# Attention over four batches with exact float32 products: the next batch's inputs made in small parts over fourteen heads

## The chip, the cores and the metric

The kernel runs on one core of one Trainium2 chip. The metric is device time in microseconds of the whole kernel, lower is better. TensorE is called PE, its weight loads PEld; VectorE is DVE, ScalarE ACT, GpSimd POOL; SyncE's DMA queue is SPq.

## The reference

Two layers over x of 4 batches x 512 tokens x 512. First cross attention with 16 heads, then a top-2 expert layer. Only the first is touched.

```python
q_hk  = (layernorm(x) @ Wq.T)                      # 512 x 128 of each head
q_big = rope(einsum('bshk,hkq->bshq', q_hk, w_kc_q))   # 384 wide
kv_r  = rope(kv_c)                                  # 1601 x 128, of each batch
q_r   = einsum('bshq,hqr->bhsr', q_big, W_qr)       # 64 wide
k_r   = einsum('bld,hdr->bhlr', kv_r, W_kr)
attn  = softmax(einsum('bhsr,bhlr->bhsl', q_r, k_r))
ctx_c = einsum('bhsl,bld->bhsd', attn, kv_r)
x     = x + concat(ctx_c @ w_kc_kv.T) @ Wo.T
```

## The kernel before

Every operand of a product is held as a high and a low half in a fast float format, and a product is three matmuls (high x high, high x low, low x high) into one bank: `split_product`. ACT makes the high half of a result (`hi`, a copy), DVE or POOL the low (`low`, a subtraction). Transposes are matmuls against the identity.

The work is a sequence of 64 heads, numbered n = 0 to 63; batch b = n // 16, h = n % 16. Each engine has its own `head(at)` with the order written out by hand; semaphores tie them together. In head n the engines make, side by side:

- the scores of four row tiles t = 0..3 in four chunks c of 402 columns (`scores`, L512), maxima and shift (DVE), exponentials (ACT, `exps`), the transposes of the exponentials in four groups through two turn banks (`turned(t, g)`, L531, high by ACT and low by DVE), and the weighted sum of values in two halves of three products each (`context`, L554);
- the query chain of head n + 1 in `item_bank`: `chain_a` (needs `xnT`, the transposed normed tokens), `chain_b` in three parts, each multiplied by DVE and summed by POOL (`rope`), and `chain_c`;
- the output of head n - 1 (`project`, `add_output`), and for n <= 16 a product of two weights (`fold_output`);
- keys: two heads share them. A pair's keys for the next pair are made in four chunks, two a head (`keys_between`), also through `item_bank`, from `kvT`, the transposed rotated inputs. SP places each chunk with four DMAs (`place_keys`), which wait for its low half.

At a batch's end the next batch's inputs are needed: `xnT` for chain_a of the next head 0, `kvT` for its keys, `kvl` (values, high and low) for its sums. `first_in` is head 14, `last_in` head 15. In head 14 SP loads x and the rotation table (`load_tokens`, `load_table`) over scratch that the heads share; DVE does statistics and norm; POOL (`rope_keys_crossed`, `rope_keys_sums`) and DVE (`rope_keys_straight`) rotate the keys' inputs, which lie in `kv_r` since head 2; PE transposes the eight groups through the turn banks (`turn_next`), six in head 14 and two in head 15; head 15 makes four chunks of the first pair's keys (`keys_ahead`), and head 0 of the next batch makes `kvl` and only then starts its sums:

```python
                if here:
                    if late:
                        pe.wait_ge(kv_lo, at.b + 1)
                        context(n, 0, 0)
                    context(n, 0, 1)
```

## Time and profile before

| | us |
|---|---|
| median of 3 runs (range) | 2486.92 (2484.32 to 2487.6) |
| profiled execution, its own time | 2489.5 |
| its span | 2487.8 |
| PE / DVE / ACT / POOL busy in the span | 2318.9 / 2033.7 / 1660.3 / 924.0 |

How to read the rows. A stretch: its bounds from:to in us from the span's start, its length, then busy us of each engine with its count of instructions, the granted PE clock (1.00 is the full 2.4 GHz, 0.50 is 1.2 GHz), the DMA engines' share and GB/s; a row "sum" adds stretches. A wait: engine, tile and line that waited, what for, us in total, times, longest. Order of time: start us, us, engine, line, operation, tile written <- tiles read, shapes, xcount, and in brackets how long the engine was idle before and what released it. Tile rows: ns min/median/max, first and last start in us. A DMA row ends with KB each and median us from issue to landing.

The bounds of the head stretches are the starts of ACT's copy `qk_hi<-item_bank`, one in each head, right behind chain_a, about a quarter into it.

### The profile page before, as it was taken

The page shows a single profiled execution, that of the slowest core. Times are in us where ns is not written, and L with a number is a line of the kernel's source. Part 1 is how long each engine was busy: PE and PEld are TensorE (multiplying, and loading weights), DVE is VectorE, ACT ScalarE, POOL GpSimd, SP SyncE. Part 2 cuts the span into 40 slices and gives each one's busy share as a digit, 9 for nine tenths or more (in the row PEclk, how much of TensorE's full clock was granted, in tenths as well). Part 3 has the DMA queues.
Part 4 walks back from the last instruction along what each step waited for, and adds up shares of the span by engine and source line. Part 5 has one row for each costly group of instructions (what it writes and reads, how often), then busy time and mean ns, then how long its engine had stood idle before and what let it go on. Part 6 is the DMA issues. An engine that isn't in the chain of part 4 may idle for free. (4 is left out here: it accounts for less than half of the span.)

```text
span 2487.8 us, 42484 instructions
## 1 busy us (share of the span) xinstructions
PE 2318.9 (93%) x14504; PEld 2081.0 (84%) x14504; DVE 2033.7 (82%) x4014; ACT 1660.3 (67%) x4293; POOL 924.0 (37%) x827
## 2 busy tenths in 40 slices
PE   4999999989999999989999999899999999758976
PEld 3898999878999999878999999789999999657754
DVE  5888888888888888988888898888888888654445
ACT  3777777766677777767777777667777777543333
POOL 1333333343333333443333333333333333033443
PEclk8999999999999999999999999999999999958988
DMA  3222222222222222212222222223222221444766
GB/s 116 60 73 67 66 65 62 67 64 65 84 69 56 56 56 56 80 47 85 68 56 56 56 56 56 62 60 86 55 55 55 56 56 38 184 169 155 243 195 211
DMA packets 119916, 206.70 MB, mean 83 GB/s; under 512 B 16596, under 2 KB 63064, under 8 KB 117656
## 3 DMA queue, kind: packets, MB, share of 16 engines
q1 hardware_dynamic: 113448, 181.16, 25.5%
q0 software_dynamic: 5680, 18.62, 2.6%
q10 hardware_dynamic: 576, 4.19, 0.4%
q8 instruction: 121, 1.98, 0.4%
q14 instruction: 91, 0.75, 0.1%
HBM read 121.86 MB, written 31.20 MB: 62 GB/s over the span
## 5 line engine op out<-in xcount | busy, mean ns | idle before, releaser
L782 ACT ACTIVATE eT_hi<-turn_bank 128x512 fp32r<-128x512 f32 (+1 forms) x1024 | 493.1, 516 | 489.2 <-PE turn_bank L544 482.1
L1148 DVE TENSOR_REDUCE mx<-score_bank 128x1 f32<-128x402 f32 (+1 forms) x1024 | 562.2, 567 | 110.4 <-PE score_bank L529 104.4
L1003 DVE TENSOR_TENSOR eT_lo<-turn_bank,eT_hi 128x512 fp32r<-128x512 f32 (+1 forms) x1024 | 570.8, 583 | 59.9 <-ACT eT_hi L782 49.3
L885 ACT ACTIVATE e<-score_bank,nmax 128x402 f32<-128x402 f32 (+1 forms) x1024 | 593.7, 596 | 8.4 <-DVE nmax L1153 3.5
L544 PE MATMUL turn_bank<-ident,e 128*128 128x128 f32 (+1 forms) x3328 | 486.2, 274 | 23.1 <-DVE eT_lo L1003 16.7
L544 PEld LDWEIGHTS turn_bank<-ident,e 128*128 128x128 f32 (+1 forms) x3328 | 401.6, 141 | 57.5 <-issue 16.9
L369 POOL TENSOR_TENSOR straight<-straight,turned_q 128x512 f32<-128x512 f32 x189 | 241.9, 1294 | 488.6 <-DVE turned_q L1013 476.2
L528 PE MATMUL score_bank<-kr,qc_hi 128*128 128x402 f32 (+1 forms) x1024 | 388.7, 380 | 11.1 <-ACT e L885 5.7
L529 PE MATMUL score_bank<-kr,qc_lo 128*128 128x402 f32 (+1 forms) x1024 | 355.2, 347 | 0.0
L347 POOL TENSOR_TENSOR qr_lo<-straight,qr_hi 128x512 fp32r<-128x512 f32 x191 | 246.4, 1305 | 8.8 <-ACT qr_hi L782 8.8
L347 POOL TENSOR_TENSOR wr_lo<-wr_in,wr_hi 128x384 fp32r<-128x384 f32 x64 | 64.7, 1011 | 477.6 <-ACT wr_hi L782 477.6
L528 PEld LDWEIGHTS score_bank<-kr,qc_hi 128*128 128x128 f32 x1024 | 194.3, 190 | 56.7 <-ACT e L885 32.9
L565 PE MATMUL ctx_bank<-eT_hi,kvl_lo 128*128 128x256 f32 (+1 forms) x1664 | 230.8, 288 | 0.0
L565 PE MATMUL ctx_bank<-eT_hi,kvl_hi 128*128 128x256 f32 (+1 forms) x1664 | 227.1, 286 | 1.5 <-DVE eT_lo L1003 1.5
L565 PE MATMUL ctx_bank<-eT_lo,kvl_hi 128*128 128x256 f32 (+1 forms) x1664 | 225.0, 285 | 0.0
L565 PEld LDWEIGHTS ctx_bank<-eT_lo,kvl_hi 128*128 128x128 f32 (+1 forms) x1664 | 211.5, 188 | 11.1
L565 PEld LDWEIGHTS ctx_bank<-eT_hi,kvl_hi 128*128 128x128 f32 (+1 forms) x1664 | 212.9, 190 | 2.4 <-DVE eT_lo L1003 1.7
L885 ACT ACTIVATION_READ_ACCUMULATOR e<-score_bank,nmax 128x1 f32 x1024 | 210.3, 205 | 0.0
L565 PEld LDWEIGHTS ctx_bank<-eT_hi,kvl_lo 128*128 128x128 f32 (+1 forms) x1664 | 207.2, 189 | 0.0
L529 PEld LDWEIGHTS score_bank<-kr,qc_lo 128*128 128x128 f32 x1024 | 195.6, 191 | 11.7 <-issue 3.8
L1077 DVE SCALAR_TENSOR_TENSOR x<-turn_bank,recip,x 128x512 f32<-128x512 f32 x256 | 180.8, 746 | 20.6 <-PE turn_bank L435 16.3
L347 POOL TENSOR_TENSOR wo_lo<-wo_in,wo_hi 128x512 fp32r<-128x512 f32 x64 | 83.2, 1300 | 293.6 <-ACT wo_hi L782 293.6
(221 smaller groups left out, 4214.8 us busy)
## 6 DMA issues: line engine op xcount, KB each, us to landing
kr<-new_keys_hi SPq DMA_DIRECT2D x186, 100.5 KB, 2.2
kr<-new_keys_lo SPq DMA_DIRECT2D x186, 100.5 KB, 2.2
wr_in<-in_w_first SPq DMA_DIRECT2D x64, 288.0 KB, 2.8
wq_in<-in_w_first SPq DMA_DIRECT2D x64, 256.0 KB, 2.6
wo_in<-wo_scratch SPq DMA_DIRECT2D x48, 256.0 KB, 2.6
h_scratch<-h SPq DMA_DIRECT2D x39, 256.0 KB, 3.1
early_ew<-in_expert_w SPq DMA_DIRECT2D x8, 1024.0 KB, 12.1
kr<-new_keys_hi SPq DMA_DIRECT2D x62, 99.0 KB, 2.2
```

Source lines behind the costliest of these rows:

```text
L347: return nc.gpsimd.tensor_tensor(out, full, f32(high), ALU.subtract)
L369: nc.gpsimd.tensor_tensor(straight[:, m, :], straight[:, m, :], turned_q[:, m % 2, :], ALU.add).then_inc(rope_sum, 1)
L528: nc.tensor.matmul(score_bank[:, c, 0:width], q[0], k, start=True, stop=False)
L529: nc.tensor.matmul(score_bank[:, c, 0:width], q[1], k, start=False, stop=True).then_inc(scores_ready, 1)
L544: mm = nc.tensor.transpose(turn_bank[g % 2][0:rows, i, :], e32[:, lt * P:lt * P + rows], ident[:])
L565: mm = nc.tensor.matmul(out, kvl[kp][0:rows, lt, :], eT[half][ep][0:rows, lt, :], start=(part == 0 and lt == 0), stop=(part == 2 and lt == ...
L782: return nc.scalar.activation(out, in_, ACT.Copy)
L885: nc.scalar.activation(e32[:, lo:lo + width], score_bank[:, c, 0:width], ACT.Exp, bias=nmax[:, at.p, t:t + 1], accum_out=sums[:, at.p, t, ...
L1003: return nc.vector.tensor_tensor(out, full, f32(high), ALU.subtract)
L1077: nc.vector.scalar_tensor_tensor(x1[:, j, :], out, recip[:, p, j:j + 1], x1[:, j, :], ALU.mult, ALU.add).then_inc(op_done, 1)
L1148: nc.vector.tensor_reduce(mx[:, c:c + 1], score_bank[:, c, 0:CHUNKS[c][2]], AX.X, ALU.max).then_inc(max_part, 1)
```

## The change

Nothing of a batch's values is changed; where and when its inputs are made is.

- The statistics of the next batch's x are taken in heads 0 and 1 (`measure_next`, root by ACT in head 1). Then heads 2 to 13 make 12 parts in a small tile `next_in`: parts 0 to 3 are a quarter of x each, normed by DVE, transposed by PE, high by ACT, low by DVE. Parts 4 to 11 are four groups of the keys' inputs (4, 4, 4 and 1 tiles), two heads each: the first rotates them wholly on POOL and makes the values' halves (high by ACT, low by POOL), the second transposes them and makes the halves.
- Each part's halves, in `ahead`, are stored to device memory at the end of SP's order for the head, and the next part's load is issued behind.
- The transposes go to `item_bank`, behind score(1,1), between chain_a and chain_b.
- At the border SP fetches the halves: `kvT` at the start of head 14 (two loads of 0.8 MB), `xnT` after chain_a of head 14 (two of 1 MB), `kvl` in head 0 (its high half after score(2,0), its low one after the last sum of head 15; 0.8 MB each).
- Key chunks: one late in head 14 and three in head 15, in place of four in head 15. In head 0 the sums stand where they do in any head.
- Batch 0 is prepared as before the first head.

```diff
+
+        self.part = self.h - 2 if self.next_batch is not None and 2 <= self.h < 2 + PARTS else None
+        self.then = self.h - 1 if self.next_batch is not None and 1 <= self.h <= PARTS else None
+        self.measures = self.next_batch is not None and self.h < 2
+
+
+    def turns(self):
+        if self.part is None or self.part >= ST and (self.part - ST) % 2 == 0:
+            return None
+        return self.part if self.part < ST else ST + (self.part - ST) // 2
 
...
+            def load_for_statistics(b, i):
+                if i == 0:
+                    for t, place_of in enumerate((flat(next_in[:]), others[0][:], others[1][:])):
+                        sp.dma_start(place_of, x[b, t * P:(t + 1) * P]).then_inc(x_in, 16)
+                else:
+                    sp.wait_ge(stat_made, b * 4 + 3)
+                    sp.dma_start(flat(next_in[:]), x[b, 3 * P:4 * P]).then_inc(x_in, 16)
+
+            def load_part(b, u):
+                if u == 0:
+                    sp.wait_ge(stat_made, b * 4 + 4)
+                if u < ST:
+                    sp.dma_start(flat(next_in[:]), x[b, u * P:(u + 1) * P]).then_inc(x_in, 16)
+                elif (u - ST) % 2 == 0:
+                    g = (u - ST) // 2
+                    tiles = GROUPS[g]
+                    t0, k = tiles[0], len(tiles)
+                    if g < 3:
+                        sp.dma_start(next_in[:], kv[b, t0 * P:(t0 + k) * P].rearrange("(t p) c -> p t c", p=P)).then_inc(kv_loaded, 16)
+                    else:
+                        sp.dma_start(next_in[0:LR, 0, :], kv[b, t0 * P:L]).then_inc(kv_loaded, 16)
+
+                    sp.wait_ge(part_stored, ((b - 1) * PARTS + u) * 32)
+                    sp.dma_start(next_trig[:, :, 0:k, :], rope_k[:, :, t0:t0 + k, :]).then_inc(rotary_in, 16)
+
+            def store_part(b, u):
+                if u < ST:
+                    sp.wait_ge(pro_lo, b * 8 + u + 1)
+                    places = [d[:, :, u * P:(u + 1) * P] for d in xnT_dram[b]]
+                    k = KD
+                else:
+                    g = (u - ST) // 2
+                    t0, k = GROUPS[g][0], len(GROUPS[g])
+                    if (u - ST) % 2 == 0:
+                        sp.wait_ge(kv_lo, 1 + (b - 1) * 4 + g + 1)
+                        places = [d[:, t0:t0 + k, :] for d in kvl_dram[b]]
+                    else:
+                        sp.wait_ge(pro_lo, b * 8 + 4 + g + 1)
+                        places = [d[:, t0 * P:(t0 + k) * P].rearrange("p (k c) -> p k c", c=P) for d in kvT_dram[b]]
+                sp.dma_start(places[0], f32(ahead[0][:, 0:k, :])).then_inc(part_stored, 16)
+                sp.dma_start(places[1], f32(ahead[1][:, 0:k, :])).then_inc(part_stored, 16)
...
                 if at.first_in:
 
-                    sp.wait_ge(exp_done, n * 16)
-                    sp.wait_ge(a_placed, at.made * 32)
-                    sp.wait_ge(b_placed, at.made * 32)
-                    load_tokens(at.next_batch)
-                    load_table()
+                    sp.wait_ge(part_stored, nb * PARTS * 32)
+                    sp.wait_ge(kr_ready, nb * 32)
+                    for half in (0, 1):
+                        sp.dma_start(f32(kvT[half][:]), kvT_dram[nb, half, :, 0:LK]).then_inc(kvT_in, 16)
                 if at.pairs_on:
                     between(0)
...
                     load_query(n + 2)
+                if at.first_in:
+
+                    sp.wait_ge(qa_ready, n + 2)
+                    for half in (0, 1):
+                        sp.dma_start(f32(xnT[half][:]), xnT_dram[nb, half]).then_inc(xnT_in, 16)
                 if at.last_in:
-                    ahead(2)
...
+                if at.h == 0 and 0 < n < B * H:
+
+                    sp.wait_ge(scores_ready, n * 16 + 9)
+                    sp.dma_start(f32(kvl[0][:]), kvl_dram[at.b, 0]).then_inc(kvT_in, 16)
+                    sp.wait_ge(pv_done, n * 2)
+                    sp.dma_start(f32(kvl[1][:]), kvl_dram[at.b, 1]).then_inc(xnT_in, 16)
...
+                if at.first_in:
+                    first(0)
                 if at.last_in:
-                    ahead(3)
-                if at.h == 2 and at.b + 1 < B:
-                    sp.wait_ge(kv_lo, at.b + 1)
-                    load_values(at.b + 1)
-
-            load_tokens(0)
+                    first(3)
+                if at.part is not None:
+                    store_part(nb, at.part)
+                if at.then is not None:
+                    load_part(nb, at.then)
+                if at.h == 0 and nb is not None:
+                    load_for_statistics(nb, 1)
+                if at.h == H - 1 and at.b + 2 < B:
+                    load_for_statistics(at.b + 2, 0)
+
...
+            def rotate_part(b, g):
+                k, made = len(GROUPS[g]), (b - 1) * 4 + g
+                trig = lambda which, lo, hi: (next_trig[:, which, 0:k, lo:hi].rearrange("p t (f o) -> p t f o", o=1)
+                                              .broadcast_to([P, k, hi - lo, 2]))
+                a, t = next_in[:, 0:k, :], next_t[:, 0:k, :]
+                pool.wait_ge(kv_loaded, 32 + (made + 1) * 16)
+                pool.wait_ge(rotary_in, 16 + (made + 1) * 16)
+                nc.gpsimd.tensor_tensor(two(t[:, :, 0:hc]), two(a[:, :, hc:C]), trig(1, 0, fc), ALU.mult).then_inc(kv_mult, 1)
+                nc.gpsimd.tensor_tensor(two(t[:, :, hc:C]), two(a[:, :, 0:hc]), trig(1, fc, hc), ALU.mult).then_inc(kv_mult, 1)
+                pool.wait_ge(kv_mult, 3 + made * 3 + 2)
+                nc.gpsimd.tensor_tensor(two(a), two(a), trig(0, 0, hc), ALU.mult).then_inc(kv_mult, 1)
+                pool.wait_ge(kv_mult, 3 + made * 3 + 3)
+                nc.gpsimd.tensor_tensor(a[:, :, 0:hc], a[:, :, 0:hc], t[:, :, 0:hc], ALU.subtract).then_inc(kv_roped, 1)
+                nc.gpsimd.tensor_tensor(a[:, :, hc:C], a[:, :, hc:C], t[:, :, hc:C], ALU.add).then_inc(kv_roped, 1)
+
+            def values_low_part(b, g):
+                k, made = len(GROUPS[g]), (b - 1) * 4 + g
+                pool.wait_ge(kv_hi, 1 + made + 1)
+                low(ahead[1][:, 0:k, :], next_in[:, 0:k, :], ahead[0][:, 0:k, :]).then_inc(kv_lo, 1)
...
             def keys_ahead(at, c):
-                n = at.n + 1
-                pe.wait_ge(pro_lo, at.next_batch * 8 + (c + 5))
+                n = at.next_batch * H
                 if c == 0:
+                    pe.wait_ge(kvT_in, at.next_batch * 48 - 16)
                     pe.wait_ge(wk_lo, n + 1)
-                elif c == 1:
-                    pe.wait_ge(kr_lo, n * 2 + 1)
+                    pe.wait_ge(rope_mult, n * 3)
                 elif c == 2:
                     pe.wait_ge(qa_lo, n + 1)
-                else:
+                elif c == 3:
                     pe.wait_ge(rope_mult, n * 3 + 3)
                 lo, width, _ = CHUNKS[c]
                 split_product(item_bank[:, 0:width], [w[:] for w in wk[0]],
                               [k[:, lo:lo + width] for k in kvT], True, True).then_inc(kr_ready, 1)
 
...
+            def turn_part(n, b, g):
+                pe.wait_ge(qa_lo, n + 2)
+                if g < 4:
+                    pe.wait_ge(xn_ready, b * 4 + g + 1)
+                else:
+                    pe.wait_ge(kv_roped, 2 + ((b - 1) * 4 + g - 3) * 2)
+                for i in range(KD if g < 4 else len(GROUPS[g - 4])):
+                    mm = nc.tensor.transpose(item_bank[:, i * P:(i + 1) * P], next_in[:, i, :], ident[:])
+                mm.then_inc(pro_turned, 1)
+
+            def part_taken(b, g):
                 pe.wait_ge(pro_lo, b * 8 + g + 1)
...
                 if at.last_in:
-                    keys_ahead(at, 0)
+                    keys_ahead(at, 1)
                 score(0, 1)
...
                 if before:
+                    if at.h == 1 and at.b > 0:
+                        pe.wait_ge(xnT_in, at.b * 48)
                     context(n - 1, 0, 2)
-                if at.last_in:
-                    keys_ahead(at, 1)
                 score(0, 3)
                 turned_before(2)
                 turned_before(3)
-                if at.last_in:
-                    turn_next(nb, 6, n - 1, 3)
...
                 turned(0, 1)
                 score(1, 1)
+                if part is not None:
+                    turn_part(n, nb, part)
                 if before:
                     context(n - 1, 1, 0, n == 1)
...
                         keys_ahead_taken(at, 2)
+                    if part is not None:
+                        part_taken(nb, part)
                     chain_b(n + 1, 0)
                 if before:
                     context(n - 1, 1, 1)
-                if at.first_in:
-                    turn_next(nb, 0, n, 0)
...
                 if at.pairs_on:
                     keys_between(at, 1)
+                if at.first_in:
+                    keys_ahead(at, 0)
                 if at.last_in:
                     keys_ahead(at, 3)
...
                 turned(2, 1)
-                if here and not late:
+                if here:
+                    if at.h == 0 and n > 0:
+                        pe.wait_ge(kvT_in, at.b * 48)
                     context(n, 0, 0, n == 0)
...
-                if at.first_in:
-                    turn_next(nb, 4, n, 2)
                 if here:
-                    if late:
-                        pe.wait_ge(kv_lo, at.b + 1)
-                        context(n, 0, 0)
                     context(n, 0, 1)
...
+            def norm_root(b, out, var):
+                act.wait_ge(var_ready, b * 5 + 5)
+                nc.scalar.activation(out[:], var[:], ACT.Sqrt).then_inc(root_ready, 1)
+
+            def part_hi(b, g):
                 act.wait_ge(pro_turned, b * 8 + (g + 1))
+                u = g if g < 4 else 2 * g - 3
+                if (b - 1) * PARTS + u > 0:
+                    act.wait_ge(part_stored, ((b - 1) * PARTS + u) * 32)
+                k = KD if g < 4 else len(GROUPS[g - 4])
+                hi(ahead[0][:, 0:k, :].rearrange("p k c -> p (k c)"), item_bank[:, 0:k * P]).then_inc(pro_hi, 1)
+
...
+            def values_hi_part(b, g):
+                k, made = len(GROUPS[g]), (b - 1) * 4 + g
+                act.wait_ge(kv_roped, 2 + (made + 1) * 2)
+                hi(ahead[0][:, 0:k, :], next_in[:, 0:k, :]).then_inc(kv_hi, 1)
+
...
+                if at.turns() is not None:
+                    part_hi(nb, at.turns())
                 if at.last_in:
                     keys_ahead_hi(at, 2)
...
+                if at.measures and at.h == 1:
+                    norm_root(nb, next_std, next_var)
                 turned(0, 2)
                 turned(0, 3)
-                if at.first_in:
-                    norm_root(nb)
                 exps(1)
-                if at.first_in:
-                    inputs_hi(nb, 0)
-                    inputs_hi(nb, 1)
...
                 turned(1, 3)
-                if at.first_in:
-                    inputs_hi(nb, 2)
-                    inputs_hi(nb, 3)
+                if at.part is not None and at.turns() is None:
+                    values_hi_part(nb, (at.part - ST) // 2)
                 if after:
                     chain_hi(n + 1, 0)
                 exps(2)
...
                 turned_before(2)
                 turned_before(3)
-                if at.last_in:
-                    inputs_low(nb, 6)
-                    inputs_low(nb, 7)
+                if at.part is not None and at.part < ST:
+                    norm_part(nb, at.part)
+                if at.measures:
+                    measure_next(nb, at.h)
                 if before and at.fold:
                     copy_o(n - 1)
-                if at.first_in:
-                    norm_stats(nb)
                 maximum(1, 0)
...
                 turned(0, 0)
                 turned(0, 1)
+                if at.turns() is not None:
+                    part_low(nb, at.turns())
                 maximum(1, 1)
                 maximum(1, 2)
                 maximum(1, 3)
```

In POOL's head, `rotate_part` stands behind the low of `wo` and `values_low_part` last. The new functions of DVE, `measure_next`, `norm_part` and `part_low`, hold the old instructions on smaller tiles.

## Rows read from the trace of the kernel before

**Rows 1.** the page's first part: busy time of each engine over the span.
```profile
PE 2318.9 (93%) x14504; PEld 2081.0 (84%) x14504; DVE 2033.7 (82%) x4014; ACT 1660.3 (67%) x4293; POOL 924.0 (37%) x827
```

**Rows 2.** stretches, summed: six later heads, four heads of batch 0, three borders.
```profile
sum 187.48, PE 187.48 PEld 172.74 DVE 168.49 ACT 140.55 POOL 72.78; mean PE 31.25 PEld 28.79 DVE 28.08 ACT 23.43 POOL 12.13
...
sum 129.26, PE 129.26 PEld 116.68 DVE 114.68 ACT 94.16 POOL 48.51; mean PE 32.31 PEld 29.17 DVE 28.67 ACT 23.54 POOL 12.13
...
sum 459.50, PE 417.45 PEld 369.78 DVE 382.11 ACT 306.62 POOL 169.57; mean PE 139.15 PEld 123.26 DVE 127.37 ACT 102.21 POOL 56.52
```

**Rows 3.** the four intervals of the second border, from head to head.
```profile
1014.67:1045.40 30.73, 30.73 (x206) 28.24 (x205) 28.43 (x57) 22.90 (x65) 10.56 (x9) 1.00 0.34 101
1045.40:1093.86 48.46, 38.90 (x238) 32.98 (x237) 39.59 (x79) 30.26 (x76) 21.01 (x17) 0.96 0.15 39
1093.86:1126.70 32.84, 32.18 (x212) 29.48 (x211) 28.75 (x57) 23.85 (x67) 12.13 (x11) 1.00 0.27 66
1126.70:1163.15 36.45, 32.92 (x209) 29.98 (x208) 30.09 (x57) 24.89 (x67) 12.92 (x11) 0.95 0.25 66
```

**Rows 4.** waits inside the first border's long interval.
```profile
POOL kv_r L392 <- DVE kv_r L1115: 12.4, 1, 12.4
...
PE turn_bank L544 <- DVE xnT_lo L1003: 2.3, 1, 2.3
```

**Rows 5.** one steady head of the later batches in order of time.
```profile
827.14 1.04 PE L544 MATMUL turn_bank<-ident,e 128*128 128x128 f32 x8
827.34 0.58 DVE L1148 TENSOR_REDUCE mx<-score_bank 128x1 f32<-128x402 f32 x1 [1.72 <-PE score_bank L529]
...
827.83 0.68 DVE L1003 TENSOR_TENSOR qk_lo<-item_bank,qk_hi 128x512 fp32r<-128x512 f32 x1
...
828.38 1.72 PE L565 MATMUL ctx_bank<-eT_hi,kvl_hi 128*128 128x256 f32 x13
...
831.30 0.76 ACT L782 ACTIVATE eT_hi<-turn_bank 128x512 fp32r<-128x512 f32 x2 [1.98 <-PE turn_bank L544]
...
831.96 0.59 ACT L885 ACTIVATE e<-score_bank,nmax 128x402 f32<-128x402 f32 x1
...
833.47 0.34 PE L528 MATMUL score_bank<-kr,qc_hi 128*128 128x402 f32 x1
...
837.29 2.54 POOL L369 TENSOR_TENSOR straight<-straight,turned_q 128x512 f32<-128x512 f32 x2 [7.76 <-DVE turned_q L1013]
...
838.99 0.62 ACT L782 ACTIVATE qr_hi<-straight 128x512 fp32r<-128x512 f32 x1
...
839.66 0.60 ACT L885 ACTIVATE e<-score_bank,nmax 128x402 f32<-128x402 f32 x1
...
841.56 0.45 PE L528 MATMUL score_bank<-kr,qc_hi 128*128 128x402 f32 x1
...
843.74 0.48 PE L565 MATMUL ctx_bank<-eT_hi,kvl_hi 128*128 128x256 f32 x2
```

**Rows 6.** input work at the borders: by tile, in order of time, and DMA landings.
```profile
L387 POOL TENSOR_TENSOR kv_t<-kv_r,trig_k x3: 1779/1780/1790, 514.6 to 1570.2; 128x832 f32<-128x832 f32 x3
...
L392 POOL TENSOR_TENSOR kv_r<-kv_r,kv_t x3: 1942/1963/1970, 533.2 to 1588.0; 128x832 f32<-128x832 f32 x3
...
L1097 DVE TENSOR_SCALAR x_next<-x_next,mv,rstd x16: 530/540/1511, 9.9 to 1579.6; 128x512 f32<-128x512 f32 x16
...
514.67 2.46 DVE L1084 BATCH_NORM_STATS2 stats<-x_next 128x6 f32<-128x512 f32 x4
...
520.58 0.76 ACT L782 ACTIVATE eT_hi<-turn_bank 128x512 fp32r<-128x512 f32 x2 [3.99 <-PE turn_bank L544]
521.36 1.28 ACT L852 ACT_TABLE_LOAD   x1
...
522.88 1.28 ACT L885 ACT_TABLE_LOAD   x1
...
x_next<-in_x SPq DMA_DIRECT2D x4, 1024.0 KB, 5.5
```

255 lines of the change are left out of this document (117 added, 138 removed).

## The prediction

> **What bounds the kernel.** I read the page's totals first, then stretches between fixed points of the heads, then waits inside a border, then one steady head in order of time. TensorE has work for 2318.9 us of a 2487.8 us span [rows 1]. Cutting the attention at the same instruction of each head (the ScalarE copy that makes `qk_hi`) gives 31.25 us for a head of the later batches (187.48 / 6) and 32.31 us for one of the first batch (129.26 / 4), with PE busy in all of it [rows 2]. So a steady head is TensorE's own work, and anything that stays off PE and off what PE waits for is free there.
>
> The borders are not like that. The three stretches from head 13 of one batch to head 1 of the next are four heads each and take 459.50 us together, with PE at 417.45 [rows 2]. Steady heads in their place would be 4 x 32.31 + 8 x 31.25 = 379.2 us. The border excess is therefore **80.3 us**, some 27 a border, and it is all that this change can win. Cut by head, one border shows where it lies: 48.46 us for the interval that ends in head 15, 32.84 and 36.45 for the next two; the one ahead of them is 30.73, a head with one chunk of keys fewer, so a chunk is worth 0.52 [rows 3]. Inside the long interval POOL's rotation waits 12.4 us for VectorE, and PE waits in turn for VectorE's lows in the turn banks [rows 4]. The granted clock of these three intervals is 0.96, 1.00 and 0.95 where a steady head has 1.00; it falls after PE has been idle, and what that costs is inside the 80.3.
>
> **What the change removes.** All of the input work in heads 14 to 0: loading and norm, rotation by POOL and VectorE, 29 transposes with their highs and lows, the high and low of the values, and the waits of both turn banks on them. It comes back as parts in heads 2 to 13 and as reloads at the border. Eight chunks of keys stand in the four intervals before and after (one late in head 14, three in head 15 now), so that work is neutral. My sum is then 80.3 less what the new parts put on PE.
>
> **Eight turned parts a batch.** Each is four transposes (one in the last), put behind score(1,1). Eight transposes take 1.04 us in a steady head, 0.13 each [rows 5], so 29 take 3.8 us, wholly on PE. They wait for `qa_lo`: PE is at that place at 828.38 while the low runs from 827.83 to 828.51, so some 0.2 us is lost each time, 1.6 a batch. Next, ScalarE's high (0.60) and VectorE's low (0.68, as for `qk_lo`) are added ahead of the maxima of tile 1. What waits behind that low are three maxima, the shift, the exponentials of tile 1 and so score(2,0). But ScalarE then idles 1.98 us for PE's transposes, which come later by the same 0.7 us as PE does, so VectorE's 0.68 runs beside it. chain_b's wait for the low is covered by context and scores that lie between (828.38 to 831.1). I take 3.8 + 1.6 = **5.4 us a batch**. Below: 3.8, the wait absorbed by a later one. Above: the whole trip on PE, 0.52 + 0.60 + 0.68 = 1.8 each, 14.4.
>
> **Four rotated parts a batch.** POOL gets two crossed products, a straight one and two sums of a quarter to a third of the old size: from 1.78 and 1.97 us for 832 columns [rows 6], 0.55 and 0.61 for 256, and 1.27 for the straight 512 (half of its x2 row), 3.6 us together. It stands behind `wo_lo`; from there POOL idles 7.76 us, until it is wanted at 837.29 [rows 5]. Hidden with some 4 us over; if it were not, both query sums behind it, and then chain_c, would wait. The low of the values goes behind POOL's last work of the head: hidden. The high of the values does cost: ScalarE makes it between turned(1,3) and the first query high, and in that stretch it has no idle left: the query high runs from 838.99 to 839.61 and the exponential from 839.66, and the scores of tile 3 keep step with the exponentials, 841.56 being the one that comes late [rows 5]. Another 0.62 us (that of a 512-column high) moves PE by nearly as much: 3 x 0.56 + 0.27 for the last = **2.0 us a batch**; between 0 and 2.2.
>
> **Norm and statistics.** The norm of a quarter is 0.54 us and stands in VectorE's 1.72 us wait for score(1,0) [rows 5, 6]: nothing; one such instruction took 1.51, still within it. The three statistics of head 0 (3/4 of 2.46, so 1.85 us) pass that gap by 0.1; one more with the aggregates in head 1 is about 1.5. I take 0.1, with 2 as the upper bound, were all of it behind other work. Square root: two table loads of 1.28 us move into head 1. The first and the root fit ScalarE's 1.98 us idle; the second delays exponentials from 831.96, so that chunk 0 is ready about 833.9 where PE asks at 833.47: **0.5 us**, from 0 to 2.8 (both loads and the root on the path).
>
> The Trainium skill has a harder figure for this (ScalarE: Activation LUTs, What ACT_TABLE_LOAD costs): a drain of about 1.38 us goes with each load. By it the gain would come out some 7 us smaller. The trace does not agree: the copy ahead of a load ends at 521.34, the load runs from 521.36 and the second load from 522.88, with the root between them [rows 6].
>
> **The border itself.** The chunk of keys in head 15 that stands between chain_a and chain_b stays. The interval with it takes 32.84, which is 31.25 + 0.52 for one more chunk + 1.07: I keep **1.0 us a batch** of waiting on `item_bank` (0 to 1.6). The reloads: a 1 MB load lands 5.5 us after issue [rows 6]. The keys' inputs (1.6 MB, by that rate 9 us) are issued at head 14's start and wanted in its last third, so some 20 us on. The x inputs (2 MB, 11 us) are issued behind chain_a of head 14 and wanted a head later; weights queued behind them are wanted in the next head too. The tightest is the values' high half (0.8 MB, 4.6 us), issued once score(2,0) of head 0 is done (833.5 in the head shown) and wanted by context(n,0,0) at 843.74 [rows 5]: 10 us for 5. All are hidden, so they cost nothing; without that cover each would cost its late time, on an idle PE. On SP's queue the part's stores and the next loads stand last in a head, behind the second key placement; queued behind them is the first key placement of the next head, which waits for work of that head anyway.
>
> **Sum.** A batch pays 5.4 + 2.0 + 0.1 + 0.5 + 1.0 = 9.0 us, three pay 27. Gain 80.3 - 27 = 53. The profiled execution took 2489.5 us (2487.8 of span and 1.7 around it), 2.6 above the median of 2486.9; 2489.5 - 53 = 2436, and by the median's level **2434 us**. With all lower bounds the parts cost 3 x 3.8 = 11 us: 2418. With all upper ones 14.4 + 2.2 + 2 + 2.8 + 1.6 = 23 a batch: 2475. The likeliest case by itself: 2422 to 2446.
>
> **Rivals.**
> - *The turned part is serial (0.12).* In a steady head PE, ScalarE and VectorE lie close, and VectorE gets 1.2 us more in heads 2 to 5. For it: VectorE's only larger idle is the 1.72 and PE never rests. Against it: the two idles above. Price 14.4 in place of 5.4, 9 x 3 = 27 us: 2461.
> - *A reload is late (0.07).* For it: 4.5 MB in about 35 us, with stores and weights on the same queue. Against it: the landing times. If the values come 5 us late, and PE's clock falls after it as at the old borders, that is 6 to 7 us each: 2454.
> - *A table load costs twice its row (0.03).* Some mechanism at the switch (a drain) shows only in a busy head. Twice 1.28 more a batch, less what the idle takes, 2.3 x 3: 2441. The page named above gives this case its reason.
> - *Slower (0.05).* SP is held at the end of each head (by POOL's values' low or by the landing of the stores), the first key placement of the next head comes late, then the copy of the next chunk, and PE waits for `item_bank`. 36 heads have a part, so it decides from 53 / 36 = 1.5 us a head. A wait beyond the cover of 3 us each, 108 us, gives 2542. Against it: the keys placed are read a head or two later, and a 256 KB store is small beside the 1 MB of [rows 6].
> - *No gain that can be told (0.02).* The border keeps its excess because something else, not the inputs, holds it: 2487. Against it: the waits name the inputs' tiles.
>
> **Numbers.** Likeliest 0.71. About 0.2% (5 us) is what a measurement here tells from no change. Faster: 0.71 + 0.12 + 0.07 + 0.03 = 0.93; same 0.02; slower 0.05. The range 2419 to 2458 leaves out the last two cases and half of the serial one and holds the rest.
>
> **What would show it.** The four intervals from head 13 to head 1 should come to about 126 us (130 in the first batch) with PE at clock 1.0 and no wait of POOL on the rotation. Heads with a turned part should be 31.9 to 32.0, with a rotated one 31.8, head 1 longer by 0.5. VectorE's wait for score(1,0) should shrink in heads 2 to 5. I am wrong if part heads are over 33 us, if PE waits for `kvT_in` or `xnT_in` at a border, or if POOL's first query sum starts after VectorE's products by more than 1 us.

## The result, and the profile after

The changed kernel takes 2429.23 us (median of 4 runs, 2427.32 to 2433.45), the one before beside it 2487.24 (4 runs): a ratio of 0.9774, 95% interval 0.9759 to 0.9789. The forecast was 2434 us, range 2419 to 2458. The profiled execution of the changed kernel took 2433.45 us, with a span of 2431.7, so the two profiled executions are 56.05 us apart.

Totals of the page, and its row of the granted PE clock over 40 slices:

```profile
PE 2300.6 (95%) x14504; PEld 2066.3 (85%) x14504; DVE 2021.9 (83%) x4004; ACT 1660.3 (68%) x4302; POOL 952.8 (39%) x887
...
PEclk8999999999999999999999999999999999858988
```

PE's 14504 instructions are as many as in [rows 1] and take 18.3 us less. The gain is at the borders, 36.6 us there by the sums below, and part of it comes back in the heads with parts. The row of the clock says nothing of the borders: nine stands for 90% or more, [rows 3] has 0.95 and 0.96, and the kernel before has the same nines from the second slice to the end of the attention. The windows below show them.

The three borders, each four intervals from head 13 of one batch to head 1 of the next, summed as in [rows 2]:

```profile
sum 382.94, PE 380.84 PEld 347.24 DVE 346.16 ACT 281.67 POOL 145.67; mean PE 126.95 PEld 115.75 DVE 115.39 ACT 93.89 POOL 48.56
```

Their length falls from 459.50 to 382.94, by 76.6 us, and PE is busy in 380.84 of it: its idle time there fell from 42 us to 2. The single borders are 130.54, 126.19 and 126.21, where I had written 130 for the first batch and 126 for the later ones. The four intervals of the second border, as in [rows 3]:

```profile
1000.07:1031.10 31.03, 31.00 (x207) 28.23 (x206) 27.74 (x56) 23.07 (x65) 12.14 (x11) 1.00 0.32 100
1031.10:1062.32 31.22, 31.22 (x209) 28.79 (x208) 28.08 (x56) 23.43 (x65) 12.14 (x11) 1.00 0.37 123
1062.32:1095.02 32.70, 32.04 (x212) 29.36 (x211) 30.16 (x60) 23.80 (x66) 12.13 (x11) 1.00 0.34 90
1095.02:1126.26 31.24, 31.24 (x209) 28.83 (x208) 29.54 (x63) 23.43 (x66) 12.15 (x11) 1.00 0.46 139
```

The 48.46 us interval of [rows 3] has become 31.22, a steady head. The clock is 1.00 in all four. The third, which begins in head 15, keeps 32.70: the chunk of keys between chain_a and chain_b. The last, which begins in head 0, holds the reload of the values' high half and takes 31.24, no more than a steady head.

What is given back lies in heads 1 to 13. One interval of each kind: the one that begins in head 1 (root), then a turned part, a rotated one, a turned one:

```profile
1126.26:1158.46 32.20, 31.71 (x209) 28.77 (x208) 28.79 (x58) 26.20 (x68) 12.12 (x11) 1.00 0.36 108
1254.25:1286.16 31.91, 31.88 (x213) 29.11 (x212) 28.68 (x57) 24.02 (x66) 12.12 (x11) 1.00 0.34 88
1286.16:1317.73 31.57, 31.57 (x209) 28.69 (x208) 28.26 (x56) 23.84 (x66) 17.31 (x17) 1.00 0.25 72
1317.73:1349.69 31.96, 31.93 (x213) 29.18 (x212) 28.73 (x57) 24.02 (x67) 12.14 (x11) 1.00 0.32 87
```

They are 0.95, 0.66, 0.32 and 0.71 above 31.25. Between the same points of head 1 and of head 62, the last that has this copy, the two kernels take 2003.32 and 1946.39 us: 56.9 less = 76.6 won at the borders, less 19.7 for roots and parts. About 1.3 us went the other way behind that point, which is mostly the expert layer (390.8 against 392.1). That need not be an effect of the change: over the changed kernel and the twelve runs below this stretch is anywhere from 385.4 to 392.1 us, with the same code.

The reloads are told by two views. DMA landings (KB each, median us from issue), and, in order of time at the third border, the issue of the values' high half and the first context that reads it:

```profile
xnT_lo<-xnT_scratch SPq DMA_DIRECT2D x3, 1024.0 KB, 7.6
kvl_hi<-kvl_scratch SPq DMA_DIRECT2D x3, 832.0 KB, 4.5
...
kvT_lo<-kvT_scratch SPq DMA_DIRECT2D x3, 801.0 KB, 5.8
```

```profile
1609.90 0.33 SPq L385 DMA_DIRECT2D kvl_hi<-kvl_scratch  x1
...
1619.60 1.81 PE L664 MATMUL ctx_bank<-eT_hi,kvl_hi 128*128 128x256 f32 x13
```

Issued at 1609.90, with a median of 4.5 us to landing, it is read at 1619.60: the cover is 9.7 us where the forecast had 10.

### The profile page after: what moved, and what is told of

Its sections match the earlier page's. It is cut to its first block and busy times, and to the rows that moved or that the text cites. A ratio compares the mean times of both kernels' runs of the same rounds, so it can differ in the third digit from the quotient of the medians.

```text
span 2431.7 us, 42697 instructions
## 1 busy us (share of the span) xinstructions
PE 2300.6 (95%) x14504; PEld 2066.3 (85%) x14504; DVE 2021.9 (83%) x4004; ACT 1660.3 (68%) x4302; POOL 952.8 (39%) x887
## 3 DMA queue, kind: packets, MB, share of 16 engines
q8 instruction: 121, 1.98, 0.4%
## 5 line engine op out<-in xcount | busy, mean ns | idle before, releaser
L627 PE MATMUL score_bank<-kr,qc_hi 128*128 128x402 f32 (+1 forms) x1024 | 389.5, 380 | 10.5 <-ACT e L984 5.1
```

The costliest lines, as they stand in the source:

```text
L627: nc.tensor.matmul(score_bank[:, c, 0:width], q[0], k, start=True, stop=False)
```

## The experiments

Effects are read from intervals between the same fixed points of the profiles, against the changed kernel's. Runs 1 to 11 are one execution each, so whole times tell little: beside runs 9 to 12 the kernel before alone spread from 2478.99 to 2493.81 us over nine executions. The runs stood on three chips, runs 1 to 4 (the kernel before beside them: 2482.64), 5 to 8 (2483.12) and 9 to 12 (2482.21), and whole times compare only within a group.

**1. Without the root.** ACT copies the variance in place of taking its root, so both table loads go too.

```diff
                 if at.measures and at.h == 1:
-                    norm_root(nb, next_std, next_var)
+                    act.wait_ge(var_ready, nb * 5 + 5)
+                    hi(next_std[:], next_var[:]).then_inc(root_ready, 1)
```

> The changed kernel with ScalarE's square root of the next batch's variances replaced by a copy of them (the root is left out, so both table loads go). In the changed kernel the interval that follows head 1 is 0.95 us over a steady head in each of three batches, where 0.5 was forecast. Theory A (table loads): the second load delays the exponentials of tile 1; without it the interval falls to 31.25 us (32.3 in the first batch), 2.9 us in all. Rival B (statistics on VectorE): the extra statistics and aggregates in head 1 cost about half of it; then the interval stays at 31.6 to 31.8.

Measured: 2425.26 us. The interval that begins in head 1, in the same batch as above:

```profile
1124.82:1156.03 31.21, 31.21 (x209) 28.77 (x208) 28.68 (x58) 23.48 (x67) 12.13 (x11) 1.00 0.36 111
```

It is 1.0 us shorter in each batch (32.27 in the first, 31.22 and 31.21 then). The root and its loads cost 1.0, all of what that interval has over a steady one, and the statistics cost nothing.

**2. The values' high later.** It moves behind the exponentials of tile 2, between turned(2,2) and turned(2,3).

```diff
                 turned(1, 3)
-                if at.part is not None and at.turns() is None:
-                    values_hi_part(nb, (at.part - ST) // 2)
...
                 turned(2, 2)
+                if at.part is not None and at.turns() is None:
+                    values_hi_part(nb, (at.part - ST) // 2)
                 turned(2, 3)
```

> The changed kernel with ScalarE's high of the values' part moved from ahead of the exponentials of tile 2 to between the last two transposed groups of tile 2, where ScalarE idles some 0.9 us. Theory A (the forecast's step): heads with a rotated part are 0.34 us over a steady head only because that copy stands ahead of exponentials that pace PE; they fall to 31.25 us, 9 x 0.34 = 3 us in all. Rival B (POOL and its port or SP's queue): rotation on POOL or the late stores cost the 0.34; then the heads stay at 31.6, or grow, since the low and the stores come later still.

Measured: 2428.08 us. The first rotated part's interval of the third batch:

```profile
1282.92:1314.19 31.27, 31.27 (x209) 28.86 (x208) 28.08 (x56) 23.95 (x66) 17.29 (x17) 1.00 0.26 72
```

31.57 to 31.27: POOL still has its 17.3 us of work there, five instructions of rotation and the low among them, and the interval is a steady one. The exponential that the copy had delayed now starts at 1295.56, right behind its shift (1295.39 and 0.14 us). So of a rotated part only ACT's copy costs, 0.33 us in each of the nine.

**3. The query's low first.** In heads with a turned part DVE makes `qk_lo` ahead of its first maximum of tile 1, to shorten PE's wait on `qa_lo`.

```diff
-                maximum(1, 0)
+                early = at.turns() is not None
+                if not early:
+                    maximum(1, 0)
                 if after:
                     dve.wait_ge(qa_hi, n + 2)
                     low(qk[1][:], item_bank[:], qk[0][:]).then_inc(qa_lo, 1)
+                if early:
+                    maximum(1, 0)
```

> The changed kernel where, in heads with a turned part, VectorE makes the low of chain_a's result ahead of the first maximum of tile 1 and not behind it. PE's transposes wait for that low. Theory A (forecast: 0.2 us of each part's 0.68 is that wait): heads with a turned part fall from 31.9 to 31.75 us, 22 x 0.2 = 4 us in all. Rival B: VectorE, which then gets its maximum later, gives it back; they stay at 31.9.

Measured: 2426.12 us. The turned part of head 5, shown above at 31.91:

```profile
1251.87:1283.64 31.77, 31.77 (x213) 29.08 (x212) 28.48 (x57) 24.00 (x66) 12.12 (x11) 1.00 0.33 88
```

Over the seven full parts of a later batch it is 0.16 us less (0.28 in the first batch): this is the wait that the forecast took at 0.2. What remains is 0.52, as much as four transposes of 0.13. The split is near, not exact: in the later batches PE's weight load still waits 0.2 us for the low in this run, where it waited 0.4, and in the first batch, where no such wait is left, 0.42 remains.

**4. The transposes in a turn bank.** The part's transposes go to `turn_bank[1]`, where the transposed exponentials of group 1 lie until DVE has made their low.

```diff
-                pe.wait_ge(qa_lo, n + 2)
+                pe.wait_ge(e_lo, n * 16 + 2)
...
-                    mm = nc.tensor.transpose(item_bank[:, i * P:(i + 1) * P], next_in[:, i, :], ident[:])
+                    mm = nc.tensor.transpose(turn_bank[1][:, i, :], next_in[:, i, :], ident[:])
...
                 turned(0, 2)
+                if part is not None:
+                    part_taken(nb, part)
                 turned(0, 3)
```

> The changed kernel with the parts' transposes written to the second turn bank in place of item_bank, at the same place: PE waits for the low of turned(0,1) before them, and turned(0,3) for the part's low. Theory A (the bank matters): that low ends some 1.4 us behind PE's place, so a head with a turned part costs 1.2 to 1.6 us more, 33.2 us, and the run 29 us more, some 2462. Rival B (only the size and the spreading of the parts matter, the waits are absorbed by PE's later waits): under 0.5 us a head, under 10 us in all.

Measured: 2463.94 us, and between heads 1 and 62 33.8 us more than the changed kernel (1980.19 against 1946.39). A turned part's interval, and PE's waits at this place between 1180 and 1320 us:

```profile
1280.97:1314.31 33.34, 31.85 (x213) 29.08 (x212) 28.75 (x57) 23.98 (x66) 12.10 (x11) 1.00 0.32 84
```

```profile
PE turn_bank L712 <- DVE eT_lo L1092: 6.0, 4, 1.5
```

PE waits 1.5 us in each of four heads for the low of the exponentials, which comes two instructions behind `qk_lo` in DVE's order. The bank is worth 1.4 us a turned part, more than any term of the parts' cost.

**5. The key chunk of head 15 earlier.** It goes to where the part's transposes stand in other heads, ahead of the context, with its low three maxima and a shift earlier.

```diff
+                if at.last_in:
+                    keys_ahead(at, 2)
                 if before:
                     context(n - 1, 1, 0, n == 1)
...
                 score(1, 3)
-                if at.last_in:
-                    keys_ahead(at, 2)
```

> The changed kernel with one chunk of keys in head 15 (c = 2) made behind score(1,1) and its low taken ahead of the maxima, as the turned parts do it, in place of behind score(1,3) with its low behind the shift. Theory A (forecast: the 1.0 us that was kept is PE waiting on item_bank for that low): the interval that follows head 15 falls from 32.69 us by 0.7 or more, toward 31.25 + 0.52 + 0.2; 2 us in all. Rival B: the excess there comes from the three chunks themselves or from the placements; then it stays at 32.7.

Measured: 2425.08 us. The interval that begins in head 15:

```profile
1061.78:1093.83 32.05, 32.02 (x212) 29.27 (x211) 30.06 (x60) 23.89 (x66) 12.12 (x11) 1.00 0.34 92
```

0.65 us less at each border (0.63 at the first), a little under the 0.7 that theory A set as its lower end. Of the 0.93 that the chunk cost beyond its own 0.52, 0.28 stays.

**6. Without the reloads.** The six loads of a border and the waits on them go; every batch uses the first batch's inputs. Parts and stores stay.

```diff
-                        sp.dma_start(f32(kvT[half][:]), kvT_dram[nb, half, :, 0:LK]).then_inc(kvT_in, 16)
...
-                        sp.dma_start(f32(xnT[half][:]), xnT_dram[nb, half]).then_inc(xnT_in, 16)
...
-                    sp.dma_start(f32(kvl[0][:]), kvl_dram[at.b, 0]).then_inc(kvT_in, 16)
...
-                    sp.dma_start(f32(kvl[1][:]), kvl_dram[at.b, 1]).then_inc(xnT_in, 16)
```

> The changed kernel without the six border loads (kvT, xnT, kvl) and the waits for them; all four batches then use the first batch's inputs. Theory A (the reloads are hidden): no interval changes by more than 0.1 us and the run is the same within 0.1%. Rival B (a reload or what queues behind it holds heads 14 to 1): the intervals from head 14 to head 1 fall by 0.5 us or more.

Measured: 2431.17 us, and 1946.52 against 1946.39 from head 1 to the last head. At the second border the interval that begins in head 15 takes 32.71, and the one that begins in head 0:

```profile
1094.21:1125.44 31.23, 31.23 (x209) 28.82 (x208) 29.54 (x63) 23.41 (x65) 12.14 (x11) 1.00 0.30 85
```

Its GB/s falls from 139 to 85 and the length stays: the reloads are hidden whole.

**7. Without reloads, parts and statistics.** The floor: what the borders' work costs when only the key chunks are left of it.

```diff
-        self.part = self.h - 2 if self.next_batch is not None and 2 <= self.h < 2 + PARTS else None
-        self.then = self.h - 1 if self.next_batch is not None and 1 <= self.h <= PARTS else None
-        self.measures = self.next_batch is not None and self.h < 2
+        self.part = None if True else self.h - 2 if self.next_batch is not None and 2 <= self.h < 2 + PARTS else None
+        self.then = None if True else self.h - 1 if self.next_batch is not None and 1 <= self.h <= PARTS else None
+        self.measures = False
```

> As the kernel without border loads, and also without the twelve parts and the statistics: no loads, norm, rotation, transposes, highs, lows or stores for the later batches. This is the floor on which the forecast's sum stands. Theory A: all heads from 2 on run at 31.25 us (32.31 in the first batch) but for the wait on one chunk of keys after head 15; the run is 23 us below the changed kernel, some 2409, and so 80.3 - 3 = 77 us below the kernel before. Rival B: some of the 23 us is not in the parts' instructions (a loss of pace from stores on the queue, clock): then the floor lies elsewhere by 5 us or more.

Measured: 2407.86 us. From head 1 to the last head, first this kernel, then the changed one:

```profile
94.16:2018.68 1924.52, 1922.54 (x12658) 1762.79 (x12657) 1722.38 (x3431) 1428.26 (x3844) 739.50 (x671) 1.00 0.23 61
```

```profile
93.24:2039.63 1946.39, 1942.01 (x12745) 1768.69 (x12744) 1749.95 (x3488) 1455.07 (x3889) 792.55 (x743) 1.00 0.30 82
```

The parts, roots and statistics cost 21.9 us. By the same points the floor is 78.8 below the kernel before. Of this 77.7 are at the borders (459.50 to 381.79), which leaves 2.6 of the 80.3 of excess, the chunk in head 15 at three borders; the other 1.1 is a few hundredths in each steady head. By whole times the floor is 75.3 below the kernel before that ran beside it (2483.12).

**8. One reload three times in a row.** The values' high half is loaded, awaited, loaded, awaited, loaded, so that it is ready some 13.5 us after its first issue where 9.7 are covered.

```diff
                     sp.dma_start(f32(kvl[0][:]), kvl_dram[at.b, 0]).then_inc(kvT_in, 16)
+                    sp.wait_ge(kvT_in, at.b * 80 - 32)
+                    sp.dma_start(f32(kvl[0][:]), kvl_dram[at.b, 0]).then_inc(kvT_in, 16)
+                    sp.wait_ge(kvT_in, at.b * 80 - 16)
+                    sp.dma_start(f32(kvl[0][:]), kvl_dram[at.b, 0]).then_inc(kvT_in, 16)
```

> The changed kernel with the values' high half loaded three times in a row in head 0, each after the one before has landed, so that it arrives late. From the forecast: cover of about 10 us, 4.6 us for one load by the rate of a 1 MB load. Theory A: three take about 14 to 15 us, PE waits 4 to 5 us in head 0 of each later batch, and its clock falls afterwards, so each border costs 5 to 8 us more: 15 to 24 us in all. Rival B (the wait is taken up by work behind it, as in the old order of head 0, or one load already fills the cover): under 3 us, or over 10 us a border.

Measured: 2446.48 us. The interval that begins in head 0, at each border:

```profile
585.05:621.99 36.94, 34.05 (x211) 30.74 (x210) 30.22 (x64) 23.52 (x65) 12.06 (x11) 0.95 0.54 170
1098.83:1136.58 37.75, 33.93 (x209) 31.13 (x208) 29.77 (x63) 23.41 (x66) 12.09 (x11) 0.91 0.53 162
1613.36:1649.75 36.39, 32.82 (x209) 30.19 (x208) 28.09 (x56) 23.41 (x65) 12.08 (x11) 0.95 0.51 158
```

They are 4.6, 6.5 and 5.1 us longer, 16.3 together. PE waits for the load 2.9, 3.8 and 3.6 us. In the second interval its busy time is 33.93 where it was 31.24, at a granted clock of 0.91. That interval in pieces of 5 us, from before the load lands:

```profile
1113.00:1118.00 5.00, 2.78 (x18) 2.22 (x16) 4.54 (x9) 3.58 (x10) 4.82 (x5) 1.00 0.60 203
1118.00:1123.00 5.00, 3.40 (x16) 3.41 (x17) 0.38 (x1) 0.00 (x0) 0.50 (x1) 0.51 1.00 328
1123.00:1128.00 5.00, 5.00 (x27) 4.40 (x26) 3.38 (x7) 2.75 (x7) 0.00 (x0) 0.81 0.37 83
```

The idle time lies in the first two; the clock falls with it to 0.51, the lower of its two levels, has a mean of 0.81 in the third, and is 1.00 again behind. A late reload is paid once in waiting and again in clock, by 0.4 to 0.7 of the wait.

**9. The turned part twice.** Transposes, high and low are each done twice; the first copies of the halves are written over the part's own input.

```diff
-                for i in range(KD if g < 4 else len(GROUPS[g - 4])):
+                for i in 2 * list(range(KD if g < 4 else len(GROUPS[g - 4]))):
...
+                hi(next_in[:].rearrange("p k c -> p (k c)")[:, 0:k * P], item_bank[:, 0:k * P])
                 hi(ahead[0][:, 0:k, :].rearrange("p k c -> p (k c)"), item_bank[:, 0:k * P]).then_inc(pro_hi, 1)
...
+                low(next_in[:].rearrange("p k c -> p (k c)")[:, 0:k * P], item_bank[:, 0:k * P], flat(ahead[0]))
                 low(flat(ahead[1]), item_bank[:, 0:k * P], flat(ahead[0])).then_inc(pro_lo, 1)
```

> The changed kernel with each turned part done twice at its place: eight transposes in place of four, two highs on ScalarE, two lows on VectorE (the second set is the one kept). Theory A (beside PE's work): the second set costs PE's 0.52 us and little more, a head with a turned part goes from 31.9 to 32.4 to 32.6. Rival B (serial trip): 0.52 + 0.6 + 0.68 = 1.8 us more, 33.7. In between, 32.7 to 33.2, would say that the idle of ScalarE and VectorE that covered one part is nearly used up by it.

Measured: 2443.40 us. The turned part of head 5 again:

```profile
1265.76:1298.37 32.61, 32.58 (x217) 29.52 (x216) 29.10 (x58) 24.50 (x67) 12.10 (x11) 1.00 0.33 86
```

A second part costs 0.70 us (the mean over all full parts of the later batches is 32.63, just above the 32.6 of theory A). If highs and lows were on the path, 1.8 more would have come. Four more transposes are 0.52 of it by the steady head's rate; 0.18 are new. The waits of this interval name two that the changed kernel's does not have:

```profile
ACT e L985 <- DVE nmax L1273: 0.6, 1, 0.6
...
PEld turn_bank L643 <- ACT e L985: 0.3, 1, 0.3
```

The second low makes the shift of tile 1 late, the exponentials wait for it, and PE's weight loads for them. With one part the shift is ready 0.2 us before ScalarE gets to it (1323.17 and 1323.38 in the rows of a turned part further down). So the idle time that hides one part's low is nearly used up by it; that these waits are the 0.18 is my reading of the trace, not a run of its own.

**10. The kernel before, without the rotation.** POOL's and DVE's rotation of the keys' inputs is left out; transposes and halves stay.

```diff
                 if at.first_in:
-                    rope_keys_crossed(at)
...
-                    rope_keys_sums(at.next_batch)
...
-                    rope_keys_straight(nb)
```

> The kernel before with the rotation of the later batches' keys left out (two products and two sums on POOL, one product on VectorE). It asks where the 80.3 us of border excess were. Theory A (turn banks and lows of the input groups hold PE, not the rotation): the three borders together fall by 5 to 12 us, VectorE's 1.9 us each and what clock goes with it. Rival B (POOL's rotation, which waits 12.4 us for VectorE, is what PE waits for): 25 us or more.

Measured: 2479.68 us. The three borders take 152.18, 149.95 and 149.29 us where they took 158.04, 148.48 and 152.98: 8.1 less, which falls in the range of theory A, and rival B's 25 is excluded. The 8.1 is not clear of noise: the kernel before is one execution of 2489.5 us, and against the nine beside this run (median 2482.21) the whole time is only 2.5 us less, within their spread. The granted clock of the three borders was 0.95, 0.98 and 0.94 and is 0.98, 0.95 and 0.95 here, and the second border, where it is lower, even grows. PE's idle time at the borders falls from 42.0 us to 38.3. So by the lengths a tenth of the excess stands behind the wait of 12.4 us on the rotation [rows 4], and nothing near all of it. In this run PE's transposes of the keys' inputs wait for their load alone.

**11. The kernel before, without the token half.** Statistics, norm, and the four transposes of x with their halves are left out; the keys' inputs stay whole.

```diff
                 if at.first_in:
-                    norm_stats(nb)
-                    norm_root(nb)
...
-                    norm(nb, 0)
...
-                    inputs_hi(nb, 0)
-                    inputs_low(nb, 0)
...
-                    turn_next(nb, 0, n, 0)
```

> The kernel before with the token half of the border work left out: load, statistics, norm, root, 16 transposes with their highs and lows in head 14 (the first batch's tokens serve all). Theory A: this half, with 1/2 of the groups and all of the norm, holds most of the long interval: the three borders fall by 30 to 45 us of 80.3, and more of the clock comes back. Rival B (the two halves wait for one another, so that leaving one out leaves the other's wait): under 20 us.

Measured: 2473.86 us. The borders take 150.93, 146.74 and 147.12, 14.7 less. The long interval of the second border and its last one (48.46 and 36.45 us in [rows 3]), and the waits inside the long one (what waited for what: us in all, times, longest):

```profile
1036.49:1081.98 45.49, 36.97 (x222) 32.58 (x221) 32.28 (x61) 25.56 (x70) 19.35 (x17) 0.92 0.15 38
1114.77:1152.48 37.71, 34.18 (x209) 31.16 (x208) 30.09 (x57) 24.88 (x66) 12.90 (x11) 0.91 0.23 63
```

```profile
ACT qr_hi L767 <- POOL straight L368: 3.8, 2, 3.5
PE score_bank L525 <- ACT e L870: 2.9, 1, 2.9
```

Theory A, that the tokens' half holds 30 us or more, fell. With it gone this long interval shrinks by 3 us only (those of the other borders by 6 and 7), the last one grows, and other waits come in their place: the query's high on POOL, which is held by the rotation, and the scores of PE on the exponentials behind it; the clock is 0.92 and 0.91. PE's idle time at the borders is 38.4 us where it was 42.0, and 6.2 of the 14.7 are the 48 transposes themselves at 0.13. By whole times this run is 8.4 us below the median of the nine beside it. That the two halves of the inputs ran side by side, so that taking one leaves the other to be waited for, fits this; no run removes both and keeps the rest of the old order.

**12. The edits of runs 2, 3 and 5 together.**

> The changed kernel with three of the edits together: values' high late (nine heads x 0.33), chain_a's low ahead of the maximum in heads with a turned part (21 x 0.2), and the third chunk of keys early (3 x 0.65). Adding up the intervals of the single runs: 3.0 + 4.2 + 1.9 = 9 us below the changed kernel, so a ratio to the kernel before of about 0.974 where the change has 0.9774. If the edits overlap (VectorE's idle used twice), it is 5 us or less.

Measured: 2418.46 us (median of 5 runs, 2416.25 to 2420.18), a ratio of 0.9743 to the kernel before, 95% interval 0.9728 to 0.9757. The intervals are those of the single edits: 31.76 for a turned part, 31.24 for a rotated one, 32.03 from head 15. From head 1 to the last head it takes 1935.90 us, 10.5 less than the changed kernel, where the single runs by the same stretch give 3.1, 4.6 and 1.8, 9.4 together. The edits add up, and the kernel beats both others: its interval of the ratio lies wholly below the change's 0.9759 to 0.9789.

## Why the prediction was right

The time, the sign and the mechanism were right; what was off are sizes of single terms. The sum had 80.3 of excess less 27 of new cost, 53; the medians lie 58.0 apart. Measured by the same points it is 80.3 less 23.4, 56.9. From a profiled execution of 2489.5 that would have been 2432.6; 1.3 us lost behind head 62, 0.5 gained ahead of head 1 and a profiled execution 4.2 above its median (the forecast took 2.6 over from the kernel before) make up the way to 2429.2. Part of the closeness is luck: the rotated parts were priced 1.0 a batch too high and the table loads 0.45 too low.

**The excess and the border (80.3, all of it to win).** Held. Run 7 wins 77.7 of it at the borders with the parts gone, and the changed kernel's borders are steady heads but for the chunk of keys. No wait of PE on a reload and none of POOL on the rotation is left there.

**Turned parts (5.4 a batch).** 5.05: seven of 0.68 and one of 0.30, as the sum of 0.52 and 0.16 to 0.2 by run 3. In the first batch a turned part costs 0.69, and its heads take 32.98 to 33.05 us. The forecast gave 31.9 to 32.0 and called over 33 a sign of being wrong; both fit the later batches alone, since the first batch's steady head is 32.31. The rows in order of time for one such part:

```profile
1318.56 0.68 DVE L1092 TENSOR_TENSOR qk_lo<-item_bank,qk_hi 128x512 fp32r<-128x512 f32 x1
...
1319.30 0.66 PE L712 MATMUL item_bank<-ident,next_in 128*128 128x128 f32 x4
...
1319.71 1.80 PE L664 MATMUL ctx_bank<-eT_hi,kvl_hi 128*128 128x256 f32 x13
1319.99 0.60 ACT L867 ACTIVATE ahead_hi<-item_bank 128x512 fp32r<-128x512 f32 x1 [0.17 <-PE item_bank L712]
...
1320.63 0.69 DVE L1092 TENSOR_TENSOR ahead_lo<-item_bank,ahead_hi 128x512 fp32r<-128x512 f32 x1
...
1322.73 0.76 ACT L867 ACTIVATE eT_hi<-turn_bank 128x512 fp32r<-128x512 f32 x2 [1.94 <-PE turn_bank L643]
...
1323.01 0.16 DVE L1271 TENSOR_REDUCE nmax<-mx 128x1 f32<-128x4 f32 x1
...
1323.38 0.59 ACT L984 ACTIVATE e<-score_bank,nmax 128x402 f32<-128x402 f32 x1
```

PE is through with `item_bank` by 1319.96. ACT's high starts at once, and DVE's low of it from 1320.63 stands ahead of the maxima of tile 1. ACT still waits 1.94 us for PE's transposes afterwards, at 1322.73, as it did 1.98 before [rows 5], and exponentials start behind that at 1323.38: high and low lie beside PE, which was the step's claim. In the heads with a norm (2 to 5 of the later batches) DVE's wait for score(1,0) shrinks from 1.7 us to between 1.0 and 1.3, as forecast.

**Rotated parts (2.0 a batch).** Too high: 1.0. The forecast let all of ACT's added copy but 0.06 delay the next exponential, 0.56, and 0.27 for the last part. It is 0.33, and 0 for the last. The rows of the first rotated part of the batch:

```profile
1288.63 0.68 POOL L481 TENSOR_TENSOR next_t<-next_in,next_trig 128x256 f32<-128x256 f32 x1
...
1291.96 0.74 POOL L487 TENSOR_TENSOR next_in<-next_in,next_t 128x256 f32<-128x256 f32 x1
...
1296.42 1.29 POOL L464 TENSOR_TENSOR straight<-straight,turned_q 128x512 f32<-128x512 f32 x1 [3.72 <-DVE turned_q L1102]
...
1298.11 0.62 ACT L867 ACTIVATE ahead_hi<-next_in 128x512 fp32r<-128x512 f32 x1
...
1298.61 0.14 DVE L1271 TENSOR_REDUCE nmax<-mx 128x1 f32<-128x4 f32 x1
...
1298.63 0.62 ACT L867 ACTIVATE qr_hi<-straight 128x512 fp32r<-128x512 f32 x1
...
1299.15 0.58 ACT L984 ACTIVATE e<-score_bank,nmax 128x402 f32<-128x402 f32 x1
```

Two copies of 512 columns, 0.62 each, start 0.52 apart (1298.11, 1298.63). And the exponential could not have started at once in any case: its shift `nmax` runs from 1298.61 for 0.14, while it starts at 1299.15. So without the copy it would have waited for DVE until about 1298.75, and the delay is 0.40, of which 0.33 reach PE; run 2 shows just this. The step missed what else the delayed instruction was waiting for. POOL's rotation ran from 1288.63 to 1292.70, 4.1 us where the forecast had 3.6: a 256-column product takes 0.68 and a sum 0.74, where scaling down the 832 columns had given 0.55 and 0.61. It left 3.72 us before the query sum, as forecast (4).

**Root and table loads (0.5 a batch).** Too low: 0.95. In order of time, the first load, the second and what follows:

```profile
1128.57 1.28 ACT L938 ACT_TABLE_LOAD   x1
...
1131.28 1.28 ACT L984 ACT_TABLE_LOAD   x1
...
1132.57 0.60 ACT L984 ACTIVATE e<-score_bank,nmax 128x402 f32<-128x402 f32 x1
...
1133.16 0.59 ACT L984 ACTIVATE e<-score_bank,nmax 128x402 f32<-128x402 f32 x1
...
1133.31 0.46 PE L627 MATMUL score_bank<-kr,qc_hi 128*128 128x402 f32 x1 [0.49 <-ACT e L984]
...
1133.89 0.42 PEld L643 LDWEIGHTS turn_bank<-ident,e 128*128 128x128 f32 x4 [0.28 <-ACT e L984]
```

Up to the first chunk of the exponentials the step was right: ready late, and PE waits 0.49 us for it at 1133.31. It stopped there. The second chunk (1133.16 to 1133.75) is late too, and the weight load of the transposes at 1133.89 waits another 0.28. Set beside run 1 and counted from the same product of chain_b, PE's score starts 0.65 us later, the transposes 0.85 and the score behind them 0.90: nearly the whole 0.95 arises at these two waits. The rival of a load at twice its row does not hold: each takes 1.28 here, and by run 1 loads and root cost 1.0 together. The Trainium skill gives a drain of about 1.38 us with each load (ScalarE: Activation LUTs, What ACT_TABLE_LOAD costs); two of them, less the 0.43 us of idle that ACT has left there, would by this estimate make the interval some 2.3 us longer than it is. The trace does not agree: the root starts at 1129.86, 0.01 us behind its load, and the exponential 0.01 behind the other.

**Statistics (0.1).** 0, by run 1. **The chunk in head 15 (1.0).** 0.93.

**Reloads (0).** 0, by run 6. Run 8 shows that the rival of a late one was priced rightly or a little low (6 to 7 us each for one 5 us late; 4.6 to 6.5 measured, with PE idle for 2.9 to 3.8) and that its condition, not its price, failed: 9.7 us of cover for 4.5.

**The serial rival (14.4 a batch)** falls with run 9, 0.70 for a doubled part. **SP's queue:** no head shows a wait that comes from it; heads with a part are all explained by the terms above. **No gain:** run 7 refutes it. That the waits named the inputs' tiles was a weak argument against it by itself: leaving out one half of the inputs wins 8 us by the border lengths of run 10 and 15 by those of run 11 (2.5 and 8.4 by whole times).

The four terms are 5.05 + 1.0 + 0.95 + 0.93 = 7.9 us a batch in the later batches, three times that 23.8 against 23.4 from the stretches.

How do the 80.3 us divide? By kind of time the rows say it: 42.0 are PE's idle time [rows 2], 11.3 the 87 transposes of three borders at 0.13, and the other 27 are PE taking longer over the same instructions. The granted clock of the three borders, 0.95, 0.98 and 0.94, makes some 18 of these 27, an estimate from PE's busy time of each border (143.44, 134.73 and 139.29 us). By cause it stays open: what the two halves of the inputs cost only together, in waits and in the old order of key chunks and late sums, no run takes apart.

## What to carry to other kernels

An excess at the seam between two phases can be read as the length of the seam less steady pieces in its place, and when steady pieces are bound by one engine, work spread over them in portions that fit other engines' idle time costs only what it puts on that engine, plus what each added instruction delays a result the engine asks for next, here 0.2 to 1.0 us. Where the portions borrow a buffer, choose the one whose last reader comes first in its engine's order: the same transposes cost 0.7 us in one bank and 2.1 in another. To price a delayed instruction, take the later of all that it waits for, and follow also the second piece behind it.

## What was not expected of the hardware

- A transfer for which PE idled 2.9, 3.8 and 3.6 us cost 4.6, 6.5 and 5.1: the granted clock of these intervals was 0.95, 0.91 and 0.95, where the changed kernel has 1.00 in the second; in the 5 us in which the wait of 3.8 ended it was 0.51.
- Two ACT copies of 128x512 with 0.62 us each start 0.52 apart, so 0.62 is more than each adds on a busy ACT.
- A 1 MB load issued right behind another one landed 7.6 us after its issue, one of 0.8 MB 5.8, and one of 0.8 MB by itself 4.5. So a landing time taken alone (5.5 for 1 MB) is too short for the second of a pair, while the forecast's sum for the pair (11 us for 2 MB, 9 for 1.6) is too long: the two of 1 MB, issued 0.5 us apart, are there after about 8.
